# Half of a softmax's last multiplication moved from GpSimd to VectorE, with one subtraction reordered, in an attention and feed-forward block

## The diff under test

Two things are changed within a slot. VectorE takes the maxima of the second half and subtracts them directly after the first half's, ahead of the mix for batch 0 of pair `c`; before, that mix stood between the halves. And VectorE multiplies the second half of the probabilities by its inverse sums itself, after it has inverted both halves and before the statistics of `f`; GpSimd multiplies the first half only. TensorE's transposes wait for a semaphore of each engine.

```diff
@@ GpSimd
-            def normalize_probabilities(pair, h):
-                pool.wait_ge(inv_ready, halves(pair, h))
-                nc.gpsimd.tensor_tensor(prob[:, :, HALVES[h]], prob[:, :, HALVES[h]],
-                                        inv[:, HALVES[h]].unsqueeze(1).broadcast_to([P, NO, P // 2]), ALU.mult)\
-                  .then_inc(prob_ready, 1)
+            def normalize_probabilities(pair):
+                pool.wait_ge(inv_ready, halves(pair, 0))
+                nc.gpsimd.tensor_tensor(prob[:, :, HALVES[0]], prob[:, :, HALVES[0]],
+                                        inv[:, HALVES[0]].unsqueeze(1).broadcast_to([P, NO, P // 2]), ALU.mult)\
+                  .then_inc(prob_pool, 1)
...
                 if b:
-                    normalize_probabilities(b, 0)
-                    normalize_probabilities(b, 1)
+                    normalize_probabilities(b)
                 if f:
                     coef1(f)
@@ VectorE
+            def normalize_probabilities(pair):
+                dve.wait_ge(inv_ready, halves(pair, 1))
+                nc.vector.tensor_tensor(prob[:, :, HALVES[1]], prob[:, :, HALVES[1]],
+                                        inv[:, HALVES[1]].unsqueeze(1).broadcast_to([P, NO, P // 2]), ALU.mult)\
+                  .then_inc(prob_dve, 1)
...
                     subtract_max(b, 0)
+                    subtract_max(b, 1)
                 if c:
                     mix(c, 0)
                 if b:
-                    subtract_max(b, 1)
                     invert_sum(b, 0)
                     invert_sum(b, 1)
+                    normalize_probabilities(b)
                 if f:
                     statistics_x(f, 1)
@@ TensorE
             def transpose_probabilities(pair):
-                pe.wait_ge(prob_ready, halves(pair, 1))
+                pe.wait_ge(prob_pool, pairs(pair))
+                pe.wait_ge(prob_dve, pairs(pair))
```

More of the change, by code:

```diff
@@ L161, in attention_ffn_block @@
         max_ready, shifted, exp_ready = sem("max_ready"), sem("shifted"), sem("exp_ready")
-        sum_ready, inv_ready, prob_ready = sem("sum_ready"), sem("inv_ready"), sem("prob_ready")
+        sum_ready, inv_ready = sem("sum_ready"), sem("inv_ready")
+        prob_pool, prob_dve = sem("prob_pool"), sem("prob_dve")
         probT_ps = sem("probT_ps")
```

## What the kernel has to compute

```python
qkv = layernorm(x) @ W_qkv + b_qkv            # q, k, v: 16 heads x 8 channels
attn = where(fenwick_mask, q @ k.T * 8 ** -0.5, -inf)
attn = softmax(attn, axis=-1)                 # max, subtract, exp, sum, divide
x = x + layernorm(attn @ v @ W_proj + b_proj)
n = layernorm(x);  prev = n shifted by one position
xr = mu_r * n + (1 - mu_r) * prev
xk = mu_k * n + (1 - mu_k) * prev             # "mix"
r = sigmoid(xr @ W_r.T);  k = square(relu(xk @ W_k.T))
x = x + layernorm(r * (k @ W_v.T))
```

## The kernel as it stood

| what | value |
|---|---|
| time, median of 3 runs | 346.06 us (345.75 to 347.13) |
| time of the profiled execution | 346.21 us |
| span of the profiled execution | 344.5 us |
| mean granted TensorE clock, share of full speed | 0.946 |
| busy: TensorE matmul / VectorE / ScalarE / GpSimd | 275.8 / 267.0 / 240.4 / 251.2 us |
| chain that ended last: GpSimd / ScalarE / TensorE / VectorE | 52% / 17% / 12% / 10% |
| GpSimd's multiplication by the inverse sums (L365) | 16 times, mean 1543 ns |

### Its profile

One profiled execution on the slowest core, in us unless ns is written; L12 is line 12 of the kernel. 1 busy time (PEld: TensorE's weight loads), 2 busy tenths in 40 slices (PEclk: granted clock), 3 DMA queues, 4 the chain that ended last, 5 costly groups with the idle time before them and its releaser, 6 DMA issues.

```text
span 344.5 us, 6290 instructions
## 1 busy us (share of the span) xinstructions
PE 275.8 (80%) x2003; PEld 204.6 (59%) x2003; DVE 267.0 (78%) x685; ACT 240.4 (70%) x693; POOL 251.2 (73%) x375
## 2 busy tenths in 40 slices
PE   0667179969997999789987999899978997892760
PEld 0322159548855986478646884688458854792550
DVE  4489758898988899898889898989798978890141
ACT  0440246795889768977797788868896779648761
POOL 5000588469986998689968998699869986797314
PEclk9969699999998999999999999899999999999596
DMA  6021002100121003100310030101010101000101
GB/s 177 6 78 45 2 0 72 54 0 3 61 63 62 2 11 110 61 0 0 122 61 0 0 122 9 52 0 61 0 61 0 51 12 62 2 1 0 63 0 61
DMA packets 7216, 13.31 MB, mean 39 GB/s; under 512 B 1312, under 2 KB 2080, under 8 KB 7200
## 3 DMA queue, kind: packets, MB, share of 16 engines
q1 hardware_dynamic: 5216, 8.85, 7.5%
q10 hardware_dynamic: 1984, 4.26, 3.4%
HBM read 4.72 MB, written 4.19 MB: 26 GB/s over the span
## 4 chain that ended last, share of the span: by engine, by line
POOL 52%; ACT 17%; PE 12%; DVE 10%; issue 6%; DMA 1%; SPq 1%; POOLq 1%; DVEq 0%
POOL pv L239 26%; POOL ln_rstd L328 13%; ACT xn L710 5%; ACT xn L621 5%; POOL prob L365 5%; DVE total L521 2%; POOL x L382 2%; PE at_ps L839 2%; POOL ln_veps L326 2%; ACT yn L624 2%; DVE qk L503 2%; DVE xk L544 2%; PE q_ps L802 1%; PE xk_ps L796 1%; DVE prob L515 1%
## 5 line engine op out<-in xcount | busy, mean ns | idle before, releaser
L503 DVE SCALAR_TENSOR_TENSOR qk<-q_ps,b_col,k_sb 128x512 f32<-128x512 f32 (+2 forms) x192 | 102.2, 609 | 15.4 <-PE q_ps L802 15.4
L239 POOL TENSOR_TENSOR pv<-probT,v_sb 128x512 f32<-128x512 f32 (+2 forms) x118 | 98.5, 866 | 3.4 <-ACT probT L661 3.4
L839 PEld LDWEIGHTS at_ps<-ident,pv 128*128 128x128 f32 x640 | 72.5, 141 | 20.8 <-issue 11.1
L839 PE MATMUL at_ps<-ident,pv 128*128 128x128 f32 x640 | 80.8, 273 | 3.9 <-POOL pv L239 3.9
L328 POOL TENSOR_TENSOR ln_rstd<-ln_veps,minus_half 128x4 f32<-128x4 f32 (+1 forms) x56 | 62.3, 1113 | 4.4
L365 POOL TENSOR_TENSOR prob<-prob,inv 128x640 f32<-128x640 f32 x16 | 24.7, 1543 | 34.7 <-DVE inv L524 33.8
L230 DVE TENSOR_TENSOR pv<-sc_ps,v_sb 128x512 f32<-128x512 f32 x64 | 40.0, 677 | 5.1 <-PE sc_ps L824 4.7
L815 PE MATMUL sc_ps<-qk,head_sum 128*32 128x512 f32 (+1 forms) x384 | 38.6, 533 | 1.6 <-DVE qk L503 1.6
L621 ACT ACTIVATE un<-u,ln_shift,ln_rstd 128x128 f32<-128x128 f32 x64 | 26.4, 483 | 9.1 <-POOL ln_shift L359 9.1
L861 PE MATMUL xk_ps<-wr_cur,xe 128*128 128x128 f32 x128 | 28.3, 307 | 3.7 <-ACT v_sb L651 2.9
L544 DVE SCALAR_TENSOR_TENSOR xk<-xe,mu_col,xm 128x128 f32<-128x128 f32 (+1 forms) x48 | 16.5, 397 | 17.8 <-ACT xm L678 17.6
(11 more groups left out here) (91 smaller groups left out, 554.6 us busy)
## 6 DMA issues: line engine op xcount, KB each, us to landing
x_sb<-in_L_attn_x SPq DMA_DIRECT2D x16, 256.0 KB, 2.8
x_res<-x_sb ACTq DMA_DIRECT2D x8, 512.0 KB, 2.9
out<-o_sb SPq DMA_DIRECT2D x7, 512.0 KB, 2.8
out<-o_sb SPq DMA_DIRECT2D x2, 256.0 KB, 2.0
w_qkv<-in_L_attn_W_qkv SPq DMA_DIRECT2D x1, 192.0 KB, 3.9
w_ffn<-in_L_ffn_W_r SPq DMA_DIRECT2D x1, 64.0 KB, 4.3
bp_all<-in_L_attn_b_proj ACTq DMA_DIRECT2D x1, 64.0 KB, 5.6
w_ffn<-in_L_ffn_W_k SPq DMA_DIRECT2D x1, 64.0 KB, 4.4
```

What stands on the lines that cost most here:

```text
L239: last = eng.tensor_tensor(pv[s][:, n, js:js + blocks, :].rearrange("p j (h d) -> p (j h) d", d=DH), probT[s][:, w, jt * H:(jt + blocks) * ...
L503: last = nc.vector.scalar_tensor_tensor(qk[s][:, n, jt, pt], q_ps[:, jt, pt], b_col[:, 0:1], k_sb[s][:, js, ps], ALU.add, ALU.mult)
L839: last = nc.tensor.matmul(at_ps[s][:, jt, :], pv[s][:, m, js, :], ident2[:, P - a:2 * P - a], start=start and m == groups[n][0] and jt == ...
```

## Expected

Two paths, GpSimd's own order and TensorE's transposes of the probabilities, were taken to meet at GpSimd's value products. Coefficients +0.5, TensorE +1 and both ends -1 us gave about 346.6 us, range 343.5 to 350 us.

## Measured

The edit cost 0.53% of the run time.

The changed kernel takes 348.27 us, the median of 22 runs (345.97 to 350.24), against 346.53 us for the kernel before in as many runs (344.83 to 348.35). The ratio is 1.0053, 95% interval 1.0037 to 1.0069: slower by half a per cent, 1.7 us. The profiled execution took 346.74 us with a span of 345.0 us (346.21 and 344.5 before), so it is one of the faster ones of its kernel and shows only 0.5 us of the loss.

The account below looks back on a forecast made before the run.

Parts of the forecast that it names:

- The likeliest outcome: Whole kernel: no change to be seen, time within 0.5% of the kernel before, chance 0.48.
- GpSimd's saving becomes a wait: GpSimd before the layernorm coefficients: about 1.6 us of multiplication saved, but the coefficients wait for VectorE's later statistics.
- The size of that step: Layernorm coefficients on GpSimd: statistics end about 0.5 us later, coefficients start within 0.1 us of where they did.
- The late mix and TensorE: Mix some 1.2 us later, TensorE's transposes about 0.75 us late, value products about 0.5 us later in two slots: +1 us.
- The gains at both ends: First and last softmax, where no mix or no coefficients stand in the way: about 1 us given back, an estimate.
- the term of the coefficients: Seven slots with layernorm coefficients on GpSimd, which wait for VectorE's later statistics: +0.5 us in all.

## Review

### Why the prediction was right in its range, and too low by most of the loss

The forecast was 346.6 us, no change to be seen, in a range of 343.5 to 350 us; the medians were 348.27 us and 346.53 us before. The range held the time. The likeliest outcome, within half a per cent, was missed by a little: the ratio is 1.0053, interval 1.0037 to 1.0069, and ten more runs of the same kernel gave 1.0031 (0.9994 to 1.0068).

**The main cause.** VectorE's new multiplication stands between the inverse sums and the statistics for the next pair, and GpSimd's next work, the layernorm coefficients, waits for these statistics; GpSimd's products of probabilities and values come behind the coefficients. A steady slot, from one opening of these products to the next where all three pairs have work, grew by about 0.2 us with the change, 1.06 us over five slots. With the multiplication moved and the rest of VectorE's order left as it was, each steady slot grew from about 36.38 to 36.97 us and the kernel took 349.98 us, ratio 1.0114 (1.0075 to 1.0153). With both parts of the change and the statistics taken ahead of the maxima instead, where VectorE had 1.2 us of idle time, it took 344.69 us, ratio 0.9955 (0.9934 to 0.9976). So the position ahead of the statistics turned a gain into a loss. The steady slots lost about 1 us by it; how the median comes to 1.7 us is not fully settled, as said below.

**GpSimd's saving becomes a wait: right.** It was said that the multiplication taken from GpSimd would come back as a wait for the statistics. GpSimd's busy time fell by 12.2 us, and its wait for the statistics rose from 3.1 us in one place to 18.7 us in eight, about 2.2 us in each steady slot.

**The size of that step: too small.** It was put at under 0.1 us a slot: 0.82 us for the multiplication, less 0.32 us of idle time filled by the reordering, less 0.45 us of slack, by which the statistics had ended before GpSimd came free. Measured, the slots with TensorE's full clock grew by 0.15 us or so, from about 36.38 to 36.54 us. The statistics did end 0.45 us later, about as forecast. What was too large was the slack: in one steady slot of each trace, read in detail, the coefficients had started 0.04 us before the recorded end of GpSimd's own multiplication (222.97 against 223.01), and now start 0.08 us after the recorded end of the statistics (223.46 against 223.38). The terms by themselves were off too. The multiplication pushed the statistics by 0.86 us, since it also waits for the second inverse sums to be complete: between the start of that inversion and the start of the statistics lay 0.47 us before and 1.33 us after. The runs put the slack nearer 0.3 us as well: the multiplication alone lengthened the slot by 0.59 us, and 0.86 - 0.59 = 0.27. The reordering gave back more than was forecast, about 0.43 us (36.97 against 36.54 us), but not enough.

**The late mix and TensorE: right in mechanism, wrong in size and in kind.** It was said that the mix would start 1.2 us later, that the transposes of the probabilities would slip by 0.75 us, and that two slots would lose 0.5 us each by it. TensorE's wait for the mix did grow from 1.61 to 2.75 us, but in the same slot the transposes slipped by 0.22 us only (from 8.91 to 9.13 us behind the first half's subtraction). And in the changed kernel the coefficients end late as well and hide nearly all of it: in three traces the steady slots with a halved TensorE clock were 36.47 to 36.64 us long, and the others 36.51 to 36.55 us. What was missed is that with the longer idle time the clock is lost more often: in the traces with the mix late, TensorE ran the feed-forward keys or the gate matmuls right behind it, or part of them, at the halved clock in 23 of 35 slots with a softmax and a feed-forward part, in those with the mix in its old place in 7 of 21. Where the coefficients do not hide it, it costs what the reordering or the earlier statistics had won: with VectorE's order alone changed and GpSimd multiplying both halves, slots took 36.02 us with the full clock and 36.30 to 36.44 with the halved one, and the kernel 346.65 us, no gain (ratio 1.0007, 0.9976 to 1.0038); with the statistics early, 35.25 and 36.45 us.

**The gains at both ends: right in size, but not in every execution.** About 1 us was to come back at the first and the last softmax. The first pair's products opened 0.3 to 0.5 us earlier in two traces, and 0.2 us earlier in a third against its own base. The slot behind it gave some of this back (35.38 us against 35.09 in the first trace of each kernel), and it varies by itself: it took 36.04 us in a second trace of the kernel before, whose code differed only for the last pair. The last softmax, measured by how long after the pair before it GpSimd opened its products, gave 1.07 us in two traces (36.23 to 35.16 us), where TensorE kept its clock; in a trace of the kernel with the last pair's products all left to GpSimd, where TensorE lost it, the same distance was 36.09 us against 36.24 in its own base.

**Taken together.** The forecast summed to +0.5 us for the coefficients, +1 us for TensorE and -1 us for both ends. The five steady slots alone lost 1.06 us and 0.93 us in two traces of the changed kernel, and 0.96 us in the pair of kernels in which VectorE takes over no value products of the last pair. That the forecast for the slots, +1.5 us over seven, lies near this is luck: the term of the coefficients was too small and that of TensorE too large, and the two misses offset each other. Those two traces of the changed kernel end only 0.5 us later than that of the kernel before, since both kept the gain at the last softmax; the median lies 1.7 us higher. The rest of the median probably lies in what differs from one execution to the next, and three such things were seen: the first slots just named, the gain at the last softmax that is lost with the clock, and a collision in the last slot, where VectorE's five value products took 3.78 us beside GpSimd's in one trace and 2.02 us in another of the very same kernel, 1.76 us apart on the way to the next residual sum. The collision was seen in two of the four traces with the late mix and in neither of the two with the mix in its old place, so it may carry a part of the loss. It is not shown to be needed for it: with no products of the last pair on VectorE the changed kernel took 351.71 us and the one before 350.46 us, 1.25 us less, though six runs of each leave their intervals overlapping. How the remaining 1 us or so is shared out among executions without a trace was not settled.

### What to carry to other kernels

Before work is moved to another engine, look at what stands behind it in that engine's order and who waits for that: here 0.8 us put ahead of some statistics cost more than was saved by 1.5 us taken from the engine that waits for them. Put moved work, or what it would delay, into a wait that the engine has anyway; the statistics, moved into 1.2 us of idle time, turned the same change from a loss (348.27 us) into a gain (344.69 us). A reordering that makes TensorE wait longer is to be priced at both of its clocks: slots of one trace with VectorE's order alone changed took 36.02 and 36.44 us.

### What the runs showed of the hardware

The same idle time ahead of TensorE's matmuls was followed by either clock. Two slots of one execution of the changed kernel, by windows: first the wait for the mix and the stretch behind it in one slot, then the same two of another (columns: busy us and instructions of each engine, granted TensorE clock, share of the DMA engines, GB/s):

```profile
core 0: us, PE busy (x) PEld busy (x) DVE busy (x) ACT busy (x) POOL busy (x), PEclk, DMA share, GB/s
179.40:182.10 2.70, 0.02 (x1) 0.00 (x0) 2.67 (x7) 2.70 (x11) 0.78 (x1) 0.91 0.50 194
182.20:186.40 4.20, 4.20 (x20) 3.17 (x21) 4.10 (x6) 3.06 (x7) 2.90 (x4) 0.67 0.00 0
142.90:145.60 2.70, 0.01 (x1) 0.00 (x0) 2.67 (x7) 2.70 (x11) 0.78 (x1) 1.00 0.50 194
145.70:148.50 2.80, 2.80 (x19) 2.32 (x20) 2.74 (x3) 2.60 (x6) 2.40 (x4) 1.00 0.00 0
```

After 2.7 us of idle time the mean granted clock of the next stretch was 0.67 in one slot and 1.00 in the other; the two matmuls of 512 columns at its head took 2.07 and 1.13 us. The Trainium skill, "TensorE: Matmul & The Clock Gate", section "What's actually happening", says that the clock has two levels, 1.2 and 2.4 GHz, and that a monitor of the engine's recent work chooses between them; matmuls at nearly twice the time in the slow slots agree.

VectorE and GpSimd can shut each other out for whole instructions, and which of them wins changes from one execution to the next. VectorE's five products of two operands in SBUF took 2.02 us when GpSimd was the one held up (an instruction of 0.2 us took 1.12) and 3.78 us when GpSimd's instructions got in between them, with GpSimd's three products at 3.56 us instead of 3.15. The Trainium skill, "SBUF — State Buffer", section "SBUF: two separate sides", states that the two engines share a pair of ports as an exclusive lock for the whole instruction, taken by whichever starts first, also where a VectorE instruction with two inputs in SBUF meets a GpSimd one that reads it; these traces agree. In the changed kernel VectorE's multiplication took 0.82 us in every slot, with GpSimd idle; with the statistics early it ran beside the coefficients, and one of their instructions of 0.20 us took 0.79 to 0.87 us in the six steady slots.
